# The second attention of a fused macaron block, taken in two halves of the keys with a running maximum, and one norm at its entry

## The diff under test

The keys and values of groups 0 and 1 are the first half of the keys, those of groups 2 and 3 the second. The program order becomes: mixture rounds of groups 0 and 1 (two rounds a feed-forward step at first), the 8 query projections, then the first half of the second attention (64 steps, first one and then three to a feed-forward step, from 22 maxima ahead), then the mixture of groups 2 and 3, then the second half of the attention, whose first 14 entries go between the last mixture rounds. A step is now 256 keys by 256 queries. The second half takes the maximum over all keys; the sums of the first half (`OACC`, `LACC`) are scaled by an exponential of the difference (`AL`) and added to it. The first half uses one bank of PSUM for maxima (3) and one for the output (6), the second two of each. The low part is made on GpSimd in seven steps of eight (before: three of four), and the sum of high and low value products moves from VectorE to GpSimd. The two norms at the entry of the attention become one, with `var * (1 + eps) + eps * eps` under the root, applied on ScalarE. While exponentials run beside the feed-forward its silu is made from a tanh.

```diff
-        Q1 = sb("Q1", [P, 4, GT], F16)
-        QB = sb("QB", [96, 4, GT], F16)
-        MX1 = sb("MX1", [P, 4, USTEPS])
+        Q1 = sb("Q1", [P, H1, GT], F16)
+        QB = sb("QB", [96, H1, GT], F16)
+        MX1 = sb("MX1", [P, H1, TG, NG])
         MR = sb("MR", [P, TG])
-        PH = sb("PH", [P, 8, GT], F16)
-        sb("BEYOND", [P, 952])
+        MTS = sb("MTS", [P, H1, TG])
+        AD = sb("AD", [P, H1, TG])
+        AL = sb("AL", [P, H1, TG])
+        LACC = sb("LACC", [P, H1, TG])
...
-            return p in (1, 2, 3) or (p == 0 and g > 0)
+            return p in (1, 2, 3, 4) or (p == 0 and g > 0)
...
+            if p == 4:
+                nc.gpsimd.tensor_scalar(m.ve[:, :], m.mv[:, :, 1], 1.0 + EPS, EPS * EPS, ALU.mult, ALU.add)\
+                    .then_inc(m.sem["var"], 1)
...
         MOE_N = closing_at[NG - 1] + A0["lo"] + 1
-        NORM_N = FFN_N + CF["lo"]
-        halves = [(r, half) for r in range(-3, NG * PAIRS + 12) for half in range(2)]
-        ROUTE_LAST = halves.index(((NG - 1) * PAIRS - 3, 0))
-        moe_at, done_halves = {}, 0
-        for n in range(MOE_N, 400):
-            if n <= NORM_N - 32:
-                upto = min(2 * (n + 1 - MOE_N), ROUTE_LAST - 16)
-            elif n <= NORM_N:
-                upto = min(2 * (n + 1 - MOE_N), ROUTE_LAST)
+        MOE_ALONE = 2 * PAIRS
+        LEAD = 22
+        A1_STEPS, A1_LAST = 64, 83
+        order_at, n, rounds = {}, MOE_N, list(range(-3, 2 * PAIRS + 11))
+        def give(n, part, *items):
+            order_at.setdefault(n, ([], []))[part].extend(items)
+        def round_of(r):
+            return [("moe", r, 0), ("moe", r, 1)] + ([("query", r - Q_AT, 0)] if 0 <= r - Q_AT < H1 else [])
+        Q_AT = PAIRS + 10
+        while rounds[0] <= Q_AT:
+            give(n, 1, *[x for r in rounds[:2] for x in round_of(r)])
+            n, rounds = n + 1, rounds[2:]
+        step = -LEAD
+        while step < A1_STEPS + 10:
+            if rounds:
+                give(n, 1, *round_of(rounds.pop(0)))
+                give(n, 0, ("att", 0, step))
+                step += 1
             else:
-                upto = min(done_halves + 2 + 2 * (done_halves < ROUTE_LAST), len(halves))
-            if upto > done_halves:
-                moe_at[n], done_halves = halves[done_halves:upto], upto
-        N_STEPS = max(moe_at) + 1
-        MOE_ALONE = min(r for n in moe_at for r, half in moe_at[n] if n > FFN_N + CF["evac"] and half == 0)
+                give(n, 0, ("att", 0, step), ("att", 0, step + 1))
+                give(n, 1, ("att", 0, step + 2))
+                step += 3
+            n += 1
+        A1_END = step
+        rounds = list(range(2 * PAIRS - 3, NG * PAIRS + 11))
+        n, MOE_BACK, step = max(n, FFN_N), max(n, FFN_N), -LEAD
+        while rounds:
+            r = rounds.pop(0)
+            give(n, 1, ("back", r, 0))
+            if r >= NG * PAIRS + 4:
+                give(n, 1, ("att", 1, step))
+                step += 1
+            give(n, 1, ("back", r, 1))
+            if r >= NG * PAIRS + 4:
+                give(n, 1, ("att", 1, step))
+                step += 1
+            if r == MOE_ALONE - 1:
+                n = max(n, FFN_N + CF["evac"])
+            n += 1
+        N_STEPS, A1_FROM = max(n, FFN_N + CF["lo"] + 1), step
+        FIRST_EXP1 = min(n for n in order_at if any(x[0] == "att" and x[2] >= 0 for x in order_at[n][0]))
...
-        FIRST, SECOND = (0, NG), (NG, NG + 1)
-        CM = dict(evac=5, turn=6, add=6, stats=6, apply=7, apply2=8, tr=9, hi=9, lo=9, k=10, v=11)
+        MOE_SPAN = dict(moe=(0, 2), back=(2, NG))
+        SECOND = (NG, NG + 1)
...
-            gi = moe_closing(r, span, "apply")
-            if gi is not None:
-                norm_apply(v, 4, gi)
-                norm_xn_wait(v, 4, gi)
-                carry_v()
-                norm_stats(v, 4, gi, 1)
-            gi = moe_closing(r, span, "apply2")
-            if gi is not None:
-                norm_apply(v, 4, gi, 1)
...
+        W_BANK = 7
+        AVLAG, SPLIT_LAG = 5, 2
+        HEADS, ROUNDS, PER = H1, H1 // 2, A1_STEPS // H1
+        OW = 2 * D1 + 1
         SCALE1 = float(D1) ** -0.5
+        A1 = dict(nm=-6, m_pe=-4, m_ev=-2, al=-1, sc=2, ot=14, add=15, mul=16)
+        T1 = dict(turn=26, split=27, project=30)
+        def max_order(ph):
+            near, far = 2 * ph, 2 * ph + 1
+            heads = [(h, ck, i) for ck in (near, far) for h in range(3) for i in range(TG)]
+            return heads + [(h, ck, i) for h in range(3, HEADS) for ck in (near, far) for i in range(TG)]
+        max_list = [max_order(0), max_order(1)]
+        def max_done(ph, h):
+            return ph * A1_STEPS + max(p for p, at in enumerate(max_list[ph]) if at[0] == h) + 1
+        def max_bank(ph, p):
+            return p % 2 if ph else 3
+        def score_bank(ph, k):
+            return (2 if ph else 4) + k % 2
+        def out_bank(ph, w):
+            return 4 + w % 2 if ph else 6
+        def row_bank(ph):
+            return 6 if ph else C_BANK
+        def on_act(k):
+            return k % 8 != 7
+        def by_act_of(step):
+            return 7 * (step // 8) + min(step % 8 + 1, 7)
+        def head_at(k, what):
+            h, rest = divmod(k - A1[what], PER)
+            return h if rest == 0 and 0 <= h < HEADS else None
+        def round_at(k, what):
+            rnd, rest = divmod(k - T1[what], 2 * PER)
+            return rnd if rest == 0 and 0 <= rnd < ROUNDS else None
...
+        def att1_half_over(eng, s):
+            eng.wait_ge(s["mx"], A1_STEPS)
+            eng.wait_ge(s["pha"], by_act_of(A1_STEPS - 1))
+            eng.wait_ge(s["plv"], A1_STEPS // 8)
+            eng.wait_ge(s["oev"], 2 * HEADS)
+            eng.wait_ge(s["post"], 2 * HEADS)
...
+        def maximum_pe(pe, s, ph, p):
+            h, ck, i = max_list[ph][p]
+            t = ph * A1_STEPS + p
+            if p == 0:
+                pe.wait_ge(moe_s["silu"], (2 + 2 * ph) * PAIRS)
+                pe.wait_ge(kv_s["free"], 4 * ph + 1)
+            if p == 1 and ph:
+                pe.wait_ge(moe_s["uc"], NG * PAIRS)
+            if i == 0 and not ph:
+                pe.wait_ge(s["qlo"], h + 1)
+            if p == 3 * TG:
+                pe.wait_ge(kv_s["free"], 4 * ph + 3)
+            if p > ph:
+                pe.wait_ge(s["mx"], t - ph)
+            nc.tensor.matmul(PS[:, max_bank(ph, p), :], Q1[:, h, i * P:(i + 1) * P], KA[:, ck * GT:(ck + 1) * GT],
                              start=True, stop=True).then_inc(s["sm"], 1)
...
+        def att1_pe(pe, s, ph, k):
+            if 0 <= k + LEAD < A1_STEPS:
+                maximum_pe(pe, s, ph, k + LEAD)
...
+                qs = slice(qh * 256, qh * 256 + 256)
+                for kk in range(2):
+                    kt = ph * 8 + 2 * j + kk
+                    out = PS[:, score_bank(ph, k), kk * 256:kk * 256 + 256]
+                    nc.tensor.matmul(out, KA[:, kt * P:(kt + 1) * P], Q1[:, h, qs], start=True, stop=False)
+                    last = nc.tensor.matmul(out, KB[:, kt * P:(kt + 1) * P], QB[:, h, qs], start=False, stop=True)
+                last.then_inc(s["st"], 1)
+            k2 = k - AVLAG
+            if 0 <= k2 < A1_STEPS:
+                w, j = divmod(k2, 4)
+                step = ph * A1_STEPS + k2
+                if on_act(k2):
...
+                bank = PS[:, out_bank(ph, w), :]
+                for kk in range(2):
+                    v = V1[:, ph * 8 + 2 * j + kk, :]
+                    for qi in range(2):
+                        at, o = kk * 256 + qi * P, qi * OW
+                        end = j == 3 and kk == 1
+                        nc.tensor.matmul(bank[:, o:o + OW], PH[:, step % RP, at:at + P], v,
+                                         start=j == 0 and kk == 0 and qi == 0, stop=False, skip_group_check=True)
+                        last = nc.tensor.matmul(bank[:, o + D1:o + OW], PL[:, step % RP, at:at + P], v[:, D1:OW],
+                                                start=False, stop=end, skip_group_check=True)
+                last.then_inc(s["av"], 1)
+            if not ph:
...
+        def att1_act(a, s, ph, k):
+            w, rest = divmod(k - 9, 4)
+            if rest == 0 and 0 <= w < 2 * HEADS:
+                h, qh = divmod(w, 2)
+                a.wait_ge(s["av"], ph * A1_STEPS + 4 * w + 4)
+                if ph:
+                    a.wait_ge(s["post"], 2 * HEADS + max(h - 1, 0))
+                elif h >= 2:
+                    a.wait_ge(s["post"], 2 * (h - 1))
+                nc.scalar.copy(OS[:, h % 2, qh * 2 * OW:(qh + 1) * 2 * OW], PS[:, out_bank(ph, w), 0:2 * OW])\
...
+            h = head_at(k, "al")
+            if ph and h is not None:
+                a.wait_ge(s["ms"], HEADS + h + 1)
+                nc.scalar.activation(AL[:, h, :], AD[:, h, :], ACT.Exp, scale=SCALE1 * MSC).then_inc(s["al"], 1)
...
+        def att1_pool(pool, s, ph, k):
+            g_ = nc.gpsimd
+            if 0 <= k < A1_STEPS and on_act(k):
```

(144 more changed lines are left out.)

483 lines of the change are left out of this document (186 added, 297 removed).

## The program it belongs to

```python
def _layernorm(x, axis=-1, eps=1e-05):
    m = jnp.mean(x, axis=axis, keepdims=True)
    v = jnp.var(x, axis=axis, keepdims=True)
    return (x - m) / jnp.sqrt(v + eps)
...
    def _L1_attn_ref(x, Wq, Wkv, Wo, norm_w, norm_b, out_norm_w, out_norm_b):
        ...
        xn = layer_norm(x, norm_w, norm_b)
        q = xn @ Wq
        kv = xn @ Wkv
        k, v = (kv[..., :DIM_HEAD], kv[..., DIM_HEAD:])
        q = q.reshape(b, n, HEADS, DIM_HEAD).transpose(0, 2, 1, 3) * SCALE
        sim = jnp.einsum('bhid,bjd->bhij', q, k) * COS_SCALE
        attn = jax.nn.softmax(sim.astype(jnp.float32), axis=-1).astype(sim.dtype)
        out = jnp.einsum('bhij,bjd->bhid', attn, v)
        out = out.transpose(0, 2, 1, 3).reshape(b, n, INNER)
        out = out @ Wo
        return layer_norm(out, out_norm_w, out_norm_b)
...
    x = L0_attn_x
    x = x + 0.5 * _L0_ffn_ref(_layernorm(x, axis=-1), L0_ffn_Wg, L0_ffn_Wu, L0_ffn_Wd)
    x = x + _L0_attn_ref(_layernorm(x, axis=-1), L0_attn_w_qkv, L0_attn_b_qkv, L0_attn_w_o, L0_attn_b_o)
    x = x + 0.5 * _L0_ffn_ref(_layernorm(x, axis=-1), L0_ffn_Wg, L0_ffn_Wu, L0_ffn_Wd)
    x = x + 0.5 * _L1_ffn_ref(_layernorm(x, axis=-1), L1_ffn_router_weight, L1_ffn_gate_up_proj, L1_ffn_gate_up_proj_bias, L1_ffn_down_proj, L1_ffn_down_proj_bias)
    x = x + _L1_attn_ref(_layernorm(x, axis=-1), L1_attn_Wq, L1_attn_Wkv, L1_attn_Wo, L1_attn_norm_w, L1_attn_norm_b, L1_attn_out_norm_w, L1_attn_out_norm_b)
    x = x + 0.5 * _L1_ffn_ref(_layernorm(x, axis=-1), L1_ffn_router_weight, L1_ffn_gate_up_proj, L1_ffn_gate_up_proj_bias, L1_ffn_down_proj, L1_ffn_down_proj_bias)
    return x
```

## The kernel as it stood

| engine | busy us | share of the span |
|---|---|---|
| TensorE matmul | 959.6 | 85% |
| TensorE weight load | 416.6 | 37% |
| VectorE | 843.1 | 75% |
| ScalarE | 668.1 | 59% |
| GpSimd | 564.9 | 50% |

### Its profile

The page is one execution under the profiler, slowest core; times in us unless marked ns, Lnnn a source line. Parts: engine busy times, 40 slices in busy tenths (PEclk is TensorE's granted clock), DMA queues, the critical chain, the costliest instruction groups (busy, mean ns, idle before and its releaser), DMA issues. The chain is left out here.

```text
span 1125.1 us, 17284 instructions; the slowest of 8 cores (1119.5 to 1125.1 us)
## 1 busy us (share of the span) xinstructions
PE 959.6 (85%) x5806; PEld 416.6 (37%) x5806; DVE 843.1 (75%) x1483; ACT 668.1 (59%) x1138; POOL 564.9 (50%) x639
## 2 busy tenths in 40 slices
PE   5979898999899998998999998979785488888846
PEld 2434333333333343333333443434332145555522
DVE  4796678888888888888785457774488679899746
ACT  5856466666666666666667654545442177677813
POOL 4988433433443344343334566655443166567833
PEclk9999999999999999999999999989887699999967
DMA  8500100000010000000000000000000000000000
GB/s 217 142 1 1 29 1 2 17 13 1 1 29 1 1 9 20 1 2 1 1 1 1 1 1 1 1 1 1 1 0 1 1 1 1 1 1 2 2 0 10
DMA packets 20007, 14.58 MB, mean 13 GB/s; under 512 B 5040, under 2 KB 17232, under 8 KB 19920
## 3 DMA queue, kind: packets, MB, share of 16 engines
q1 hardware_dynamic: 19920, 13.48, 4.7%
HBM read 10.06 MB, written 0.26 MB: 9 GB/s over the span
## 5 line engine op out<-in xcount | busy, mean ns | idle before, releaser
L746 POOL TENSOR_TENSOR HL<-H,HH 128x512 f16<-128x512 f32 x256 | 300.9, 1178 | 367.5 <-ACT HH L716 365.1
L1599 DVE TENSOR_REDUCE MX<-PS 128x2 f32<-128x1024 f32 x128 | 155.9, 1218 | 13.2 <-PE PS L1581 13.2
L716 ACT CAST HH<-H 128x512 f16<-128x512 f32 x256 | 156.7, 612 | 14.7 <-DVE H L812 14.5
L1592 ACT ACTIVATE P<-PS 128x1024 f32<-128x1024 f32 x128 | 131.2, 1025 | 40.3 <-PE PS L1575 39.5
L709 ACT ACTIVATE SG<-PS 128x512 f32<-128x512 f32 x150 | 89.5, 597 | 109.1 <-PE PS L355 108.5
L804 DVE SCALAR_TENSOR_TENSOR SG<-SG,PS 128x512 f32<-128x512 f32 x150 | 102.8, 686 | 65.5 <-ACT SG L709 64.0
L1415 POOL TENSOR_TENSOR PL<-P,PH 128x512 f16<-128x512 f32 x96 | 116.9, 1236 | 58.4 <-ACT PH L1393 54.9
L812 DVE SCALAR_TENSOR_TENSOR H<-SG,PS 128x512 f32<-128x512 f32 x106 | 72.5, 684 | 91.7 <-PE PS L355 65.9
L706 ACT ACTIVATE SG<-PS 128x512 f32<-128x512 f32 x106 | 63.1, 595 | 85.5 <-PE PS L355 85.0
L816 DVE TENSOR_TENSOR H<-SG,PS 128x512 f32<-128x512 f32 x150 | 103.0, 687 | 5.2
L353 PE MATMUL PS<-XTH,WG 128*128 128x512 f16 x256 | 98.2, 384 | 9.0 <-issue 3.9
(11 more groups left out here) (252 smaller groups left out, 1929.7 us busy)
## 6 DMA issues: line engine op xcount, KB each, us to landing
WST<-in_L_ffn_Wg SPq DMA_DIRECT2D x8, 256.0 KB, 6.1
WST<-in_L_ffn_Wu SPq DMA_DIRECT2D x8, 256.0 KB, 5.9
WST<-in_L_ffn_Wd SPq DMA_DIRECT2D x8, 256.0 KB, 7.9
KR<-KQ SPq DMA_DIRECT2D x48, 32.0 KB, 1.9
QA<-KQ SPq DMA_DIRECT2D x48, 32.0 KB, 1.9
X<-in_L_attn_x SPq DMA_DIRECT2D x4, 256.0 KB, 7.7
RMD<-in_L_ffn_down_proj SPq DMA_DIRECT2D x1, 512.0 KB, 9.7
RWQ<-in_L_attn_Wq SPq DMA_DIRECT2D x1, 256.0 KB, 4.6
```

The lines of the kernel that those rows point to most:

```text
L716: nc.scalar.copy(HH[:, m % 4, :], H32[:, m % 4, :]).then_inc(s["hi"], 1)
L746: nc.gpsimd.tensor_tensor(HL[:, m % 4, :], H32[:, m % 4, :], HH[:, m % 4, :], ALU.subtract).then_inc(s["h"], 1)
L1592: nc.scalar.activation(P0[:, k % PRING, :, :], PS[:, S0_BANK:S0_BANK + 2, :], ACT.Exp, scale=float(D0) ** -0.5).then_inc(s["p32"], 1)
L1599: nc.vector.reduce_max(MX0[:, u % 2, i, 2 * pair:2 * pair + 2], PS[:, M0_BANK:M0_BANK + 2, :], AX.X)\
```

## Measured

Slower: a run takes 8.6% more time than it did.

The changed kernel takes 1225.2 us (median) against 1128.05 us for the kernel before; the ratio is 1.0861, with an interval of 1.084 to 1.0883. The forecast was 1115 us.

A forecast was written before the change was run, and what follows sets the result against it. Limits: TensorE beside the feed-forward, latency chains in the mixture alone; VectorE and TensorE were busiest in the attention. First half +73, between halves -8, second half -81, last 53 us about +2: -14, with a little more, 1115 us (1094 to 1139).

The forecast's parts named there:

- the price of the first half beside the feed-forward: 660 us to first half's end: about 4 mixture rounds fewer (-9), 64 steps at 1.12 us (+72), about 10 us stalls: +73.
- some 10 us of stalls at the single banks: First half: about 10 us lost at the single maximum bank and the single output bank, emptied every four steps.
- The strongest way to the other side: In-order queues: first half some 1.5 us a step, two groups' mixture alone 4.5 us a round; about 1145 us; slower 0.19.
- a slower mixture: Part of the 1145 us case: the mixture of two groups alone runs at 4.5 us a round.
- The second half: Second attention: about 64 steps near 1.3 us, 170 becomes 86, plus 3 us for merging and draining: -81.
- The stretch between the halves: First half's end to second half's first score: 105 us before, changed by +16, -10, -6 and -8: -8.
- more rounds: Between the halves: 16 mixture rounds alone where 11 stood, at about 3.3 us each: +16.
- the hidden closing of the feed-forward: Between the halves: the closing of the last feed-forward group no longer shows: -10.
- the norm and the early maxima: Between the halves: second norm gone (-6), fewer than 28 maxima at 682 ns ahead of step 0 (-8).
- The single norm: Between the halves: the second norm goes, -6; its scaling alone is 3.9 us for two groups.

## Looking back

### Why the prediction was wrong

It forecast 1115 us and a gain; the kernel takes 1225.2 us, 97 us more than before.

**The main cause: the place of the maxima in VectorE's list, with one bank behind them.** The first half of the attention was put beside the feed-forward, where TensorE has little time free and was to keep running. In it TensorE may write a row maximum only when VectorE has reduced the one before, and VectorE's list had that reduction behind the same feed-forward step's activation product and gate product, which need TensorE's newest results. So about once per feed-forward step TensorE stopped for up to 2.8 us, with the scores and values behind the maximum stopped too: 26.7 us from 730 to 820 us and 28.3 us from 820 to 940 us. With the stops the granted clock fell to 0.87 and 0.88. Moving VectorE's work of the first one or two attention steps beside each feed-forward step ahead of the feed-forward's, and nothing else, gave 1174.2 us: 51 of the 97 us. TensorE's waits ahead of the maxima of the first half fell from 55.0 to 21.1 us. That one bank is the other half of the tie follows from the program, where each maximum waits for the reduction of the one before; a second bank was not tried. The Trainium skill, PSUM — Partial Sum Buffer, section "Engine vs sequencer instructions", says that the queues of ScalarE, VectorE and GpSimd are strictly first in, first out and that matmuls start in program order; the timeline of the changed kernel agrees: a maximum lay ready for 4.1 us before its reduction began, and for 2.1 us of them VectorE idled on another operation's input.

**The step that failed** is the price of the first half beside the feed-forward. The prediction took 64 steps at TensorE's 1.12 us each, and some 10 us of stalls at the single banks, for a total of 210 us from 660 us to the end of the first half; it took 302 us. That is 92 of the 110 us by which the forecast missed. It had read correctly that TensorE was the fullest engine there (122 of 137 us busy), but a price by busy time holds only if the lists of the engines let TensorE run on. The 10 us of stalls came from no measurement; TensorE lost 55.0 us ahead of the maxima alone. The strongest way to the other side that the prediction named, 1145 us, put the first half at 1.5 us a step because of the in-order queues: the right mechanism, at about a quarter of its size (24 of 92 us); its other part, a slower mixture, did not come.

With VectorE's order changed and the second half's merge later, this stretch still took 248 us, 38 more than forecast. There the work itself was under-priced too: TensorE was busy 78 us more than before, where the forecast had 63, and idle 33 us more instead of 10. Run alone behind the feed-forward, the 64 steps kept TensorE busy 70.6 us, with 22 of their maxima still to be added to that.

The kernel that ran the first half behind the feed-forward instead of beside it took 1194.7 us, and the 64 steps 81.3 us of it. So overlapping as the change did it (1225.2 us) lost against not overlapping, and overlapping with VectorE's order changed (1174.2 us) won against it.

**The second half** was to cost about 1.3 us a step and took 1.63 (104.3 us). VectorE waited in its list 8 times, 29.4 us in all, for GpSimd's sum of the products, which the change had moved off VectorE and which stood one step ahead of its reader. With the addition three steps later and the turn and projection of two heads five steps later this wait was 2.8 us, the second half took 91.1 us, and the kernel 1208.4 us, 16.8 us less. GpSimd was not full (75 of 104 us busy, and 76 of 91 us in the faster kernel): these results were asked for too early. How much the addition gave and how much the projection is not shown; TensorE's waits ahead of the maxima fell only from 12.6 to 10.5 us.

**What was right, and by luck.** The stretch between the halves, with two groups' mixture alone, was forecast at 97 us and took 97.1 us, but its parts did not come as reckoned. The forecast took the 105 us of the kernel before, added 16 us for more rounds, and took off 10 us for the hidden closing of the feed-forward and 14 us for the norm and the early maxima. By the mixture's activations on ScalarE (971.8 to 1014.5 us now, 808.0 to 846.7 us before) it went otherwise. Up to the first of them it took 9.9 us, against 11.0 us before, so the closing gave 1 us there and not 10. From the first to the last it took 42.7 us against 38.7 us, 4 us more and not 16, as the rounds came every 2.8 us or so instead of 3.3. From there to the first exponential it took 44.5 us against 54.8 us, 10 us less where 14 were forecast. The errors cancelled, and that is luck.

The single norm was said to help, and does. Put alone into the kernel before, with its scaling on ScalarE and a closing one round shorter, it gave 12.6 us (1114.3 us) instead of the 6 us reckoned. Only 3.0 us of that lie in the closing of the last group; the rest had been gained before it.

**What is left.** With VectorE's order changed and the merge later, both together, the kernel took 1160.6 and 1158.8 us. Against the kernel before with the single norm alone, 1114.3 us, the new order still costs some 45 us. From 660 us to the end of the first half TensorE was busy 78 us more than before and idle 33 us more. From 725 to 791 us, ahead of the first exponential, it was idle 21 us: 11.4 us still ahead of maxima, 10 us where queries, norms, keys and values take turns in one bank. Between the halves it took 98 us. The second half then takes the place of the whole second attention, at 91.1 us instead of 166.3 from its first to its last exponential. By this account even the full removal of those 33 us would have left the new order some 13 us behind, an estimate. How low the idle time could be brought was not tried.

**The clock.** The same 949 matmuls of the first half were busy 113.5 us at a granted clock of 0.90 and 98.5 us at 1.00, once the stops were fewer and shorter; in the 79 us ahead of it TensorE was busy 48.3 us at 0.87, and 41.6 us at 0.97. So of the 53 us by which the two stretches shrank some 22 go with the clock and 31 are idle time. The kernel's matmuls of 512 columns show 0.38 us at the upper level, 2.4 GHz, and 0.63 us at the lower, 1.2 GHz. The Trainium skill, TensorE: Matmul & The Clock Gate, section "HAM oscillation — how this bites in real kernels", describes a matmul kernel whose waits bring the clock down between bursts. The trace agrees in that, 0.90 with 34.5 us idle of 148, 1.00 with 15.5 us of 114. It differs in the length of the waits: the section has 3 to 5 us, and here TensorE never stood still for more than 2.8 us from 735 to 962 us.

### What to carry to other kernels

Before pricing work by an engine's free time, follow one buffer that the moved work turns over each step (here a bank: matmul, reduction, next matmul) through the lists of both engines, and ask which operation stands ahead of its release and what that operation waits for. A single buffer whose release stands behind the other work's newest result ties two pipelines together at their full latency; two cheap orders to try are the release first, and the reader of another engine's result a few steps later. And when a change bundles parts, price them apart: here one part alone was a gain of 1.1% inside a loss of 8.6%.

### What the runs showed of the hardware that was not expected

The granted clock was lower where TensorE had many short stops, none of them long. In the changed kernel, from 820 to 940 us, it had 14 stops ahead of a maximum, 28.3 us in all and the longest 2.8 us, no other stop there was longer, and the granted clock averaged 0.88. With VectorE's order changed these stops were 10.6 us in 11 times, over the 114 us from the first to the last exponential of the first half, and the clock was 1.00. In the kernel with the first half behind the feed-forward, in the 44 us of the leading maxima alone, TensorE was busy 18.7 us, with one stop of 6.2 us and 18.0 us in stops ahead of the maxima; the clock was 0.57, and 0.96 over the next 81 us.
